# The band mask of a local attention moved from TensorE products to GpSimd selects, with PV two key tiles behind

## The diff under test

GpSimd gets a step "band" after each key tile's exponentials: two affine selects over the four heads' exponentials, one for queries too early and one for queries too late, each writing zero outside the band. Together they cover every exponential of the tile once. The mask product is gone; each head's score product now starts and closes its own part of the bank. PV waits for the select and not for the exponential, and runs two tiles behind the scores. What follows on PV (yout, yturn, ynorm, and the stages of post) moves one step later. The eight sends of a batch are spread over three steps, and V is copied at step 2.

```diff
             steps += banks[1:2]
-            if v >= 1:
-                steps.append(("pv", b, v - 1))
-                if v % 4 == 0:
+            steps.append(("band", b, v))
+            if v >= 2:
+                steps.append(("pv", b, v - 2))
+                if v % 4 == 1:
                     steps.append(("yout", b, v // 4 - 1))
...
             elif b > 0:
-                steps.append(("pv", b - 1, 4 * NG - 1))
-                steps.append(("yout", b - 1, NG - 1))
+                steps.append(("pv", b - 1, 4 * NG - 2 + v))
+                if v == 1:
+                    steps.append(("yout", b - 1, NG - 1))
...
             if 2 <= b + 1 < B and v == 0:
-                steps += [("stack", b + 1, 0), ("stack", b + 1, 1), ("vcopy", b + 1)]
+                steps += [("stack", b + 1, 0), ("stack", b + 1, 1)]
+            if 2 <= b + 1 < B and v == 2:
+                steps += [("vcopy", b + 1)]
...
-    steps.append(("pv", B - 1, 4 * NG - 1))
-    steps.append(("yout", B - 1, NG - 1))
+    steps += [("pv", B - 1, 4 * NG - 2), ("pv", B - 1, 4 * NG - 1), ("yout", B - 1, NG - 1)]
...
-    steps = [[], [("yturn", b, NG - 1), ("ynorm", b, NG - 1)], [("pturn", b, 0)], [("proj", b, 0), ("pturn", b, 1)],
+    send = sends(b, 0) if b < B - 1 else []
+    steps = [[], [], [("yturn", b, NG - 1), ("ynorm", b, NG - 1)], [("pturn", b, 0)], [("proj", b, 0), ("pturn", b, 1)],
...
-             [("gate", b, 1)], [("top2", b, 0)], [("rank", b, 0), ("gates", b, 0), ("send", b, 0)]]
-    return steps[v] if v < len(steps) else []
+             [("gate", b, 1)], [("top2", b, 0)], [("rank", b, 0), ("gates", b, 0)] + send[0:2], send[2:5], send[5:8]]
+    return steps[v]
...
+def sends(b, part):
+
+    t0, t1, _ = routed(b, part)
+    return [("send", b, part, t, k) for t in range(t0, t1) for k in range(TOPK)]
...
+                elif kind == "band":
+                    b, v = step[1:]
+                    kt, n = v % 4, 16 * b + v
+                    lo, hi, c0 = queries_of(kt)
+                    pool.wait_ge(exp_ready, 2 * n + 2)
+
+                    early = PR[:, n % P_BUFS, :, 0:P - c0]
+                    pool.affine_select(early, early, [[0, GROUP], [1, P - c0]], ALU.is_ge, zero, base=c0,
+                                       channel_multiplier=-1)
+                    late = PR[:, n % P_BUFS, :, P - c0:hi - lo]
+                    pool.affine_select(late, late, [[0, GROUP], [-1, hi - lo - (P - c0)]], ALU.is_ge, zero,
+                                       base=2 * WINDOW - P, channel_multiplier=1).then_inc(band_cut, 1)
...
-                    nc.tensor.matmul(bank_, ident_b,
-                                     CB[:, C_MT + c0:C_MT + c0 + w].unsqueeze(1).to_broadcast([P, 2, w]),
-                                     start=True, stop=False, skip_group_check=True)
                     for h in range(2):
                         hh = GROUP * g + 2 * pair + h
                         last = nc.tensor.matmul(bank_[:, h, :], KS[0:ROWS, b % 2, hh, kt * P:(kt + 1) * P],
-                                                QS[0:ROWS, b % 2, hh, lo:hi], start=False, stop=(h == 1),
+                                                QS[0:ROWS, b % 2, hh, lo:hi], start=True, stop=True,
...
-                    pe.wait_ge(exp_ready, 2 * n + 2)
+                    pe.wait_ge(band_cut, n + 1)
```

More of the change, by code:

```diff
@@ L165, in schedule @@
             steps += banks[1:2]
-            if v >= 1:
-                steps.append(("pv", b, v - 1))
-                if v % 4 == 0:
+            steps.append(("band", b, v))
+            if v >= 2:
+                steps.append(("pv", b, v - 2))
+                if v % 4 == 1:
                     steps.append(("yout", b, v // 4 - 1))
-                if v % 4 == 1 and v > 1:
+                if v % 4 == 2 and v > 2:
                     steps.append(("yturn", b, v // 4 - 1))
@@ L204, in schedule @@
             ("gturn", b, 1), "high", ("gate", b, 0), ("gate", b, 1), ("top2", b, 0), ("gates", b, 0), ("rank", b, 0),
-            "high", "low", ("scores2", b), ("top2", b, 1), ("gates", b, 1), ("rank", b, 1), ("send", b, 0),
-            ("send", b, 1), ("table",)]
+            "high", "low", ("scores2", b), ("top2", b, 1), ("gates", b, 1), ("rank", b, 1), *sends(b, 0), *sends(b, 1), ("table",)]
     for step in last:
@@ L368, in build @@
         k_ready, exp_ready, pv_done = sem("k_ready"), sem("exp_ready"), sem("pv_done")
+        band_cut = sem("band_cut")
         y_out = sem("y_out")
@@ L547, in _ @@
             pool.wait_ge(setup_done, 3)
+            zero = pool.to_reg(0.0)
             for step in steps:
@@ L579, in _ @@
                     b = step[1]
[L580 to L588, removed]
+                    t, k = step[3:]
+                    t0, t1, n = routed(*step[1:3])
+                    if (t, k) == (t0, 0):
+                        pool.wait_ge(pos_ready, n + 1)
+                        pool.wait_ge(gates_ready, n + 1)
+                        pool.wait_ge(rows_copied, b + 1)
+                    pool.indirect_dma_start(
+                        xs[:, :], bass.IndirectOffsetOnAxis(POS[:, t, k:k + 1], 0),
+                        XR[:, t, k, :], None).then_inc(sent, 16)
+                elif kind == "band":
[9 more added lines that the diff above has]
+                                       base=2 * WINDOW - P, channel_multiplier=1).then_inc(band_cut, 1)
             def scatter(j):
```

## What the kernel has to compute

```python
scores = jnp.einsum('bhqd,bhkd->bhqk', qh, kh) * scale
dist = jnp.abs(idx[None, :] - idx[:, None])
scores = jnp.where(dist[None, None] > WINDOW, -jnp.inf, scores)   # WINDOW = 64
attn = jax.nn.softmax(scores, axis=-1)
y = jnp.einsum('bhqk,bhkd->bhqd', attn, vh)
...
x = x + jnp.tanh(g_xattn[0]) * (y @ W_proj.T + b_proj)
x = x + jnp.tanh(g_ffn[0]) * moe(layernorm(x))    # top 2 of 8 experts, silu(x W1) * (x W2), then W3
```

## Where the time went without the edit

| what | value |
|---|---|
| median of 3 runs (lowest, highest) | 511.36 us (503.73, 513.07) |
| profiled execution: time, span | 505.14 us, 503.3 us |
| granted TensorE clock, mean | 0.875 |
| busy: PE, DVE, ACT, POOL | 382.2, 309.7, 173.1, 103.0 us |
| first and last mask product start | 64.9 us, 270.1 us |

### One profiled run, no edit

How to read it: one execution, slowest core, us unless ns; L and a number is a source line. 1 busy time by engine, 2 the same in 40 slices (tenths; PEclk the granted TensorE clock), 3 DMA queues, 4 the chain that set the end, 5 groups by cost and what they waited for, 6 DMA issues and landing times.

```text
span 503.3 us, 10008 instructions
## 1 busy us (share of the span) xinstructions
PE 382.2 (76%) x3431; PEld 221.8 (44%) x3435; DVE 309.7 (62%) x673; ACT 173.1 (34%) x282; POOL 103.0 (20%) x99
## 2 busy tenths in 40 slices
PE   0749588988698969979795541999999999999800
PEld 0314245535364435635452440466555555555500
DVE  3647736999577967663886799354544444444426
ACT  1100033472154523435777441433333333333200
POOL 2330002001100800023104325022222222222310
PEclk9967878998798798969979755999999999999975
DMA  6995891499800770016026915487766666665559
GB/s 191 227 254 131 173 403 44 132 312 220 305 1 1 194 188 1 3 31 226 1 54 205 369 52 159 88 135 155 140 126 125 125 125 127 125 125 115 106 200 321
DMA packets 97097, 75.74 MB, mean 150 GB/s; under 512 B 71663, under 2 KB 80175, under 8 KB 97039
## 3 DMA queue, kind: packets, MB, share of 16 engines
q1 hardware_dynamic: 85282, 63.21, 49.7%
q0 software_dynamic: 3408, 9.34, 5.8%
q10 hardware_dynamic: 8368, 2.67, 2.2%
HBM read 34.59 MB, written 13.42 MB: 95 GB/s over the span
## 4 chain that ended last, share of the span: by engine, by line
PE 57%; DVE 21%; DMA 11%; issue 5%; SPq 3%; POOL 2%; ACT 1%; POOLq 0%; DVEq 0%; ACTq 0%
PE PT L1187 11%; PE PS L1187 10%; PE PY L1187 5%; PE PM L1187 5%; PE PS L1060 4%; PE PK L1097 4%; DVE MX L787 3%; PE PY L1118 3%; PE PK L1102 3%; DVE MXW L852 3%; DMA W1S<-yt 2%; PE PS L1053 2%; DMA QS<-PART 2%; PE PM L1128 2%; PE PM L1160 2%
## 5 line engine op out<-in xcount | busy, mean ns | idle before, releaser
L631 ACT ACTIVATE PR<-PK 128x384 f32<-128x384 f32 (+1 forms) x128 | 65.4, 543 | 91.5 <-PE PK L1102 90.9
L787 DVE TENSOR_REDUCE MX<-PS 128x3 f32<-128x480 f32 (+1 forms) x96 | 56.1, 600 | 40.1 <-PE PS L1060 38.9
L593 POOL DMA_INDIRECT yt<-PR,XG x39 | 37.2, 955 | 134.0 <-DVE PR L989 133.4
L1097 PE MATMUL PK<-CB 128*128 128x384 bf16 (+1 forms) x128 | 51.0, 398 | 6.3 <-DMA QS<-MT 4.8
L1102 PE MATMUL PK<-QS,KS 99*128 99x192 bf16 (+1 forms) x256 | 50.8, 283 | 0.0
L586 POOL DMA_INDIRECT xs<-XR,POS x32 | 35.0, 1094 | 59.8 <-DVE XR L952 47.5
L1053 PE MATMUL PS<-CB 128*128 128x96 bf16 (+3 forms) x192 | 27.3, 227 | 24.9 <-DVE MX L787 9.7
L681 ACT ACTIVATE VA<-VA 128x512 f16<-128x512 f32 x39 | 24.5, 629 | 56.1 <-DVE VA L978 56.1
L981 DVE TENSOR_TENSOR VA<-VA 128x512 f16<-128x512 f32 x39 | 27.0, 692 | 27.1 <-ACT VA L681 27.1
L1118 PE MATMUL PY<-PR,VA 128*32 128x192 f32 (+1 forms) x512 | 41.3, 392 | 0.9 <-ACT PR L631 0.9
L1060 PE MATMUL PS<-KS,QS 96*32 96x160 bf16 (+2 forms) x1024 | 38.5, 248 | 0.0
(11 more groups left out here) (181 smaller groups left out, 601.5 us busy)
## 6 DMA issues: line engine op xcount, KB each, us to landing
W1S<-w SPq DMA_DIRECT2D x27, 512.0 KB, 7.6
KS<-PART SPq DMA_DIRECT2D x24, 256.0 KB, 6.5
QS<-PART SPq DMA_DIRECT2D x24, 256.0 KB, 8.6
C<-w SPq DMA_DIRECT2D x8, 512.0 KB, 5.6
W1S<-yt SPq DMA_DIRECT2D x8, 512.0 KB, 7.5
VA<-w SPq DMA_DIRECT2D x5, 512.0 KB, 9.4
X<-x SPq DMA_DIRECT2D x4, 512.0 KB, 10.9
W1S<-ctx_t SPq DMA_DIRECT2D x4, 512.0 KB, 6.7
```

Source lines behind the costliest of these rows:

```text
L593: pool.indirect_dma_start(yt[:, :], bass.IndirectOffsetOnAxis(XG[:, j, 0:1].bitcast(U32), 0), YO[:, j % 4, :], None).then_inc(f_sent[j % 4 ...
L631: nc.scalar.activation(PR[:, n % P_BUFS, 2 * pair:2 * pair + 2, 0:w], PK[pair][:, 0:2 * w].rearrange("p (h q) -> p h q", h=2), ACT.Exp).th ...
L787: nc.vector.tensor_reduce(MX[:, b % 2, t, h0:h0 + nh], PS[i % 2][:, 0:nh * BAND].rearrange("p (h c) -> p h c", h=nh), AX.X, ALU.max).then_ ...
L1097: nc.tensor.matmul(bank_, ident_b, CB[:, C_MT + c0:C_MT + c0 + w].unsqueeze(1).to_broadcast([P, 2, w]), start=True, stop=False, skip_group ...
```

## Expected

The prediction took the attention steps as bound by a chain passing between TensorE and VectorE. Gain 18 less 2 and 4 us gave 12 us off 511.4, and a little more for VectorE starting earlier: 496 us, 478 to 514 in 8 of 10.

## Measured

New time over old: 1.056, so slower.

The changed kernel takes 535.6 us (median of 4 runs, 532.2 to 540.7) against 510.0 us of the kernel before measured with it: a ratio of 1.056, 95% interval 1.049 to 1.063. It is slower by 25.6 us.

The account below looks back on a forecast made before the run.

Parts of the forecast that it names:

- A gain of 18 us from the mask products: 64 attention steps: removing 128 mask products (51.0 us busy, 4% of the last-ending chain) gains 18 us gross.
- the busiest engine of these stretches: Attention steps, 64.9 to 270.1 us: TensorE busiest at 31.4 and 35.4 of 40 us, VectorE close behind, neither alone setting pace.
- Selects of 0.9 to 2.3 us a step, 69 to 131 us in all: GpSimd's selects over 57,344 exponentials per partition, bounded by its copy and two-input addition; below the 3.2 us step, mostly hidden.
- 6 us for what is not hidden: Selects' unhidden cost: about 2 us at the last batch's end and 4 us for layer-norm square roots.
- 2 us at the end of the last batch: End of the last batch: the select between the last exponential and PV costs about 2 us, not hidden.
- 4 us for square roots that stand behind selects: GpSimd's layer-norm square roots wait behind selects, perhaps 2 us in some batches, 4 us in all.
- the last 3.4 us down to 496 us: A little more gain if TensorE's shorter queue lets VectorE start earlier, giving about 496 us.
- The strongest way to the other side: Selects at 3.5 ns an element, 200 us: GpSimd sets steps at 3.7 us, kernel near 540 us; slower by over 2%: 0.15.

## Looking back

### Why the prediction was wrong

**The main cause of the measured outcome: the selects went onto GpSimd, whose low busy share says nothing of its in-order queue and of who waits for it, and they cost 28.7 us.** With the selects and the waits for them left out the changed kernel takes 506.9 us, with them 535.6 us. About a third of that, 9.2 us, comes through TensorE's waiting for selects; 19.5 us stay when nothing on TensorE waits for them. On the other side of the account, taking the mask products away is worth only 1 to 3 us, within the scatter of the runs (508.1 us with the new order and the real products, 506.9 us with neither products nor selects). The new order by itself costs nothing (508.1 us against 509.2 us of the kernel before).

**A gain of 18 us from the mask products, read from their 4% share of the chain that ended last: wrong, it was 1 to 3 us.** A share of the chain is what stood there, not what goes if it is taken out. And the 51 us of busy time that the prediction took off TensorE were in good part not there to take: the recorded times of neighbouring products overlap, and TensorE's busy time fell by only 14.3 us (380.6 to 366.3 us). Of the missing 36 us, 27.0 us were overlap and 9.3 us went into the other products, recorded as longer at a mean granted clock of 0.850 in place of 0.879. TensorE then waited elsewhere, while VectorE kept its 309 us. The prediction called TensorE the busiest engine of these stretches; in one of its two windows VectorE was (33.1 against 31.4 of 40 us).

**Selects of 0.9 to 2.3 us a step, 69 to 131 us in all: right.** They took 83.1 us, 1.3 us a step. The step where the prediction failed is the conclusion from it, that what fits into a step of 3.2 us and has two tiles of lag is mostly hidden. It allowed 6 us for what is not hidden, and left out what else stands in GpSimd's queue and what GpSimd does to VectorE:

- Sends stood ahead of selects. In one place three sends held the queue for 5.1 us, and TensorE was idle for 4.85 us ahead of the product with V (PV) that needed the select behind them; in all PV waited 22.9 us for selects. With one send behind each select in place of two, three and three the kernel took 524.3 us, 11.3 us less.
- With the selects in GpSimd's queue but PV not waiting for them, the kernel still took 526.4 us, 19.5 us above the kernel without selects. With TensorE doing the real mask products and the same unneeded selects beside, it took 523.9 us against 508.1 us, at a clock of 0.864. So 16 to 20 us come from the selects in GpSimd's queue without any wait of PV. That is their work and also their own waits: in the changed kernel GpSimd stood 109.9 us waiting for exponentials, and whatever came next in its queue waited with it. No run parts the two. Spreading the sends as well brought 522.5 us, no clear gain. GpSimd's share of the chain that ended last went from 3% to 7%, VectorE's from 21% to 22%, which points to the queue rather than to slower VectorE work; a share is no proof, as the mask products show.
- A part of that is seen in VectorE: its busy time grew by 9.6 us (309.5 to 319.1 us) beside the selects. Reductions did not change (655 and 656 ns), a subtraction of two SBUF operands went from 1226 to 1341 ns, and a small operation of two SBUF operands from 224 to 543 ns, while another of the same size kept its 226 ns. The Trainium skill, in "GPSIMD Engine Reference", section "Specifications", says that GpSimd's SBUF interfaces are shared with VectorE, with contention for instructions with two SBUF inputs or in a two-port mode; by that rule the trace agrees in the main, as several operations with two SBUF inputs slowed and the reductions did not. The idle time ahead of the layer norm's scalings doubled (3.5 to 7.0 us), waiting for GpSimd's square roots and sends. How the 16 to 20 us divide between queue and VectorE was not tried and stays open.

**2 us at the end of the last batch, where the select stands between the last exponentials and PV: too small.** In the kernel before the last product with V started within 0.1 us of the last exponentials, in the changed kernel 8.7 us after them, as sends stood ahead of the last selects.

**4 us for square roots that stand behind selects: not seen in that place.** VectorE's scalings waited 1.9 us for GpSimd's roots before the change and 1.9 us after it. These two terms were the only ones for what GpSimd's queue does, 6 us; the selects cost 28.7 us.

**The sum.** 18 - 2 - 4 gives 12 us and so 499.4 us; the last 3.4 us down to 496 us, for a VectorE that starts earlier, had no row behind them, and VectorE's busy time did not fall.

**The strongest way to the other side was the wrong one.** It gave about 540 us, near the measured 535.6 us, but by selects of 3.5 ns an element, with which GpSimd would set the pace. That the numbers lie close is luck. They took 83.1 us for 57,344 elements, 1.45 ns each. The kernel got slower with cheap selects.

**The clock is not the main cause.** In the changed kernel the mean granted clock fell from 0.875 to 0.807, and the first theory after the result was that the missing products did this. Putting them back as filler raised the clock to 0.848 and left the time at 538.0 us, but the filler is work too. The stronger sign is the kernel with the real products and unneeded selects: at a clock of 0.864 it lost 15.9 us all the same. With one send a step the filler took the time from 524.3 to 518.0 us, so once the sends are out of the way a higher clock is worth at least some 6 us. The Trainium skill, "TensorE: Matmul & The Clock Gate", Part 1, says that activity releases the throttle and that it is on by default; the filler's higher clock agrees in direction, while stretches with TensorE busy for 9.95 of 10 us stood at half clock, which this case leaves unexplained.

### What to carry to other kernels

Before work is moved to an engine with a low busy share, list what else its in-order queue holds and who waits for each of those: a step's selects of about 1 us behind three sends of 5 us reach PV after 6 us. Ask also for what the moved work itself waits, as all that is queued behind it will wait too. Ask what it shares with the engine that is already near the limit; here some of VectorE's two-operand work got slower beside the selects. And price a removal by the spacing of the starts, or by taking the work out alone if it can be: products recorded with 51 us were worth 1 to 3 us.

### What was not expected of the hardware

- An operation of VectorE on 64 columns took 224 ns on average without selects and 543 ns with them in the kernel, while 128x1024 reductions kept 1208 ns.
- The recorded times of neighbouring products on TensorE overlap: 0.38 us each at starts 0.22 us apart. TensorE's groups add up to 461.6 us where its busy time is 380.6 us.
- Two selects over 1024 elements took 747 + 688 ns in the changed kernel, 16% more than a copy of 1024 elements (1238 ns before) and well below a two-input addition (2346 ns).
- TensorE stood at half clock while busy for 9.95 of 10 us, in a stretch of the kernel with one send a step; with 128 more products in the kernel the same stretch ran at full clock. Why is open.
